# Causal mask of an attention layer: added by VectorE instead of by a TensorE matmul

**Profiler page.** One profiled execution on the slowest core, in us unless ns is written; L12 is line 12 of the kernel. 1 busy time (PEld: TensorE's weight loads), 2 busy tenths in 40 slices (PEclk: granted clock), 3 DMA queues, 4 the chain that ended last, 5 costly groups with the idle time before them and its releaser, 6 DMA issues.

```text
span 977.0 us, 19145 instructions
## 1 busy us (share of the span) xinstructions
PE 922.5 (94%) x6340; PEld 806.6 (83%) x6340; DVE 755.5 (77%) x2139; ACT 477.9 (49%) x1098; POOL 566.5 (58%) x335
## 2 busy tenths in 40 slices
PE   5989999999999999999999999999999999989997
PEld 3868878887988888888888788879888888878886
DVE  7888887889887887888788878898878888753222
ACT  4755544545354545554555445453545555532332
POOL 4896798078915793379607980779157991012223
PEclk9999999999999999999999999999999999999999
DMA  6400010000100010001000100001000000000111
GB/s 223 124 1 2 25 39 1 1 0 24 38 1 0 24 38 1 0 24 38 1 0 24 38 1 1 0 24 38 1 0 24 0 1 13 1 22 12 43 43 55
DMA packets 20697, 23.16 MB, mean 24 GB/s; under 512 B 1600, under 2 KB 18336, under 8 KB 20640
## 3 DMA queue, kind: packets, MB, share of 16 engines
q1 hardware_dynamic: 20640, 22.57, 7.2%
HBM read 15.75 MB, written 2.10 MB: 18 GB/s over the span
## 4 chain that ended last, share of the span: by engine, by line
PE 70%; DVE 19%; ACT 6%; issue 4%; DMA 0%; ACTq 0%; DVEq 0%
PE cb L1045 8%; PE cb L1055 7%; PE pj L889 7%; PE pj L891 7%; PE pj L890 7%; PE sx L889 5%; DVE attT_lo L785 4%; PE sx L891 4%; PE sx L890 4%; PE sx L935 3%; PE sx L1076 3%; PE tr L1063 3%; ACT attT_hi L393 3%; DVE sig L697 3%; PE tr L1076 2%
## 5 line engine op out<-in xcount | busy, mean ns | idle before, releaser
L347 POOL TENSOR_SCALAR hit<-idx_now,lut_bc 128x576 f32<-128x576 int32 x128 | 296.1, 2313 | 9.4
L352 POOL TENSOR_TENSOR w_acc<-w_acc,hit 128x576 f32<-128x576 f32 x128 | 182.7, 1427 | 13.1
L338 POOL TENSOR_TENSOR w_lo<-w_raw,w_hi 128x512 fp32r<-128x512 f32 x24 | 30.8, 1283 | 198.5 <-ACT w_hi L393 198.3
L393 ACT ACTIVATE v<-pj 128x512 f32<-128x512 f32 x64 | 38.4, 599 | 185.4 <-PE pj L891 185.4
L758 DVE SCALAR_TENSOR_TENSOR att_mem<-cb,r_den,beta 64x128 f32<-64x128 f32 x384 | 117.0, 344 | 4.2
L889 PE MATMUL pj<-xT_hi,w_hi 128*128 128x512 f32 x256 | 112.4, 439 | 2.3 <-DVE xT_lo L648 1.8
L386 POOL TENSOR_TENSOR hT_lo<-h_f,hT_hi 128x512 fp32r<-128x512 f32 x24 | 32.3, 1352 | 124.6 <-ACT hT_hi L393 124.6
L1055 PE MATMUL cb<-mem,sig 128*128 128x129 f32 (+1 forms) x768 | 102.9, 276 | 0.0
L891 PE MATMUL pj<-xT_hi,w_lo 128*128 128x512 f32 x256 | 102.3, 399 | 0.0
L890 PE MATMUL pj<-xT_lo,w_hi 128*128 128x512 f32 x256 | 101.2, 395 | 0.0
L1055 PEld LDWEIGHTS cb<-mem,sig 128*128 128x128 f32 (+1 forms) x768 | 89.7, 173 | 3.9
(11 more groups left out here) (132 smaller groups left out, 2361.9 us busy)
## 6 DMA issues: line engine op xcount, KB each, us to landing
idx_now<-looked SPq DMA_DIRECT2D x8, 288.0 KB, 2.4
looked<-w_acc SPq DMA_DIRECT2D x8, 288.0 KB, 2.4
xn<-in_L_attn_x SPq DMA_DIRECT2D x4, 512.0 KB, 8.8
w_raw<-in_L_attn_Wk SPq DMA_DIRECT2D x8, 256.0 KB, 2.6
w_raw<-in_L_attn_Wq SPq DMA_DIRECT2D x8, 256.0 KB, 3.2
w_raw<-in_L_attn_Wv SPq DMA_DIRECT2D x8, 256.0 KB, 3.7
xn<-in_L_attn_Wo SPq DMA_DIRECT2D x1, 2048.0 KB, 8.5
x_in<-in_L_attn_x SPq DMA_DIRECT2D x16, 128.0 KB, 2.6
```

The costliest lines, as they stand in the source:

```text
L347: nc.gpsimd.tensor_scalar(hit[:, k % 2, :], idx_now[:, :], float(k), lut_bc[:, k:k + 1], ALU.is_equal, ALU.mult).then_inc(hit_done, 1)
L352: nc.gpsimd.tensor_tensor(w_acc[:, :], w_acc[:, :], hit[:, k % 2, :], ALU.add).then_inc(acc_done, 1)
L393: return nc.scalar.activation(dst, src, ACT.Copy)
```

**Timings so far.**

- median of 3 timed runs: 980.26 us (979.15 to 983.12)
- span of the profiled execution, first to last instruction: 977.0 us
- TensorE matmul busy: 922.5 us, 94%
- VectorE busy: 755.5 us, 77%
- GpSimd busy: 566.5 us, 58%
- ScalarE busy: 477.9 us, 49%
- mean granted TensorE clock, of full speed: 0.998
- chain that ended last: TensorE 70%, VectorE 19%, ScalarE 6%, issue 4%

**Task.**

```
xn = layernorm(x)                       # x: 8 x 256 x 256
q, k, v = xn @ Wq, xn @ Wk, xn @ Wv     # 16 heads of 128; segments of 64 tokens
for each segment (a scan over 4 of them):
    scores  = q @ k^T / sqrt(128);  scores = where(causal_mask, scores, -inf)
    att_dot = softmax(scores) @ v
    att_mem = sigma(q) @ mem / (sigma(q) @ z)          # sigma = elu + 1
    delta   = v - sigma(k) @ mem / (sigma(k) @ z)
    mem, z  = mem + sigma(k)^T @ delta, z + sum(sigma(k))
    out     = (sigmoid(beta) * att_mem + (1 - sigmoid(beta)) * att_dot) @ Wo
return x + out * silu(ffn(xn))          # ffn: gated, weights looked up in a table of 16
```

**Patch.** VectorE adds the mask to the scores on their way from PSUM (sx) into the buffer of the probabilities (prob, in SBUF). The maximum waits for that addition and reads prob, the exponentials read prob and write it in place. TensorE no longer multiplies an identity with the mask into the bank; each block of scores starts its own accumulation.

```diff
+        masked = sem("masked")
...
             def softmax_exp(w, h):
                 act.wait_ge(max_done, 2 * w + h + 1)
                 for k in range(TPB):
-                    done = nc.scalar.activation(prob[:, h, k, :], sx[h][:, k * P:(k + 1) * P], ACT.Exp,
+                    done = nc.scalar.activation(prob[:, h, k, :], prob[:, h, k, :], ACT.Exp,
                                                 bias=s_negmax[:, h, k:k + 1])
                 done.then_inc(prob_done, 1)
...
             def softmax_max(w, h):
                 dve.wait_ge(s_done, 2 * w + h + 1)
-                nc.vector.reduce_max(s_negmax[:, h, :], sx[h][:, :].rearrange("p (k t) -> p k t", t=P), AX.X,
-                                     negate=True).then_inc(max_done, 1)
+                nc.vector.tensor_tensor(prob[:, h], sx[h][:, :].rearrange("p (k t) -> p k t", t=P),
+                                        mask_b[:, :].unsqueeze(1).to_broadcast((P, TPB, P)), ALU.add)\
+                    .then_inc(masked, 1)
+                dve.wait_ge(masked, 2 * w + h + 1)
+                nc.vector.reduce_max(s_negmax[:, h, :], prob[:, h], AX.X, negate=True).then_inc(max_done, 1)
...
                 out_ = sx[h]
-                mm(out_[:, :].rearrange("p (k t) -> p k t", t=P), ident_b[:, :],
-                   mask_b[:, :].unsqueeze(1).to_broadcast((P, TPB, P)), start=True, stop=False)
                 for k in range(TPB):
                     done = mm(out_[:, k * P:(k + 1) * P], q_raw[:, h, k * P:(k + 1) * P],
-                              k_raw[:, h, k * P:(k + 1) * P], start=False, stop=k == TPB - 1)
+                              k_raw[:, h, k * P:(k + 1) * P], start=True, stop=True)
                 done.then_inc(s_done, 1)
```

**Forecast.** At each step's end VectorE, almost without a gap, was taken to set the pace while TensorE waits. Odd steps 22 us plus even steps 6 us made 28: 980 + 28 = 1008 us; predicted 1007, 8 in 10 between 995 and 1019.

**Outcome.** Run time went up by 1.7%.

The kernel after takes 997.75 us (median of 4 executions, 995.54 to 999.46), the kernel before 979.70 us (4 executions, 978.46 to 983.12): ratio 1.0174, 95% interval 1.0152 to 1.0196, that is 18 us more. The time lies in the predicted range, near its lower end.

The account below looks back on a forecast made before the run.

Parts of the forecast that it names:

- Even steps: End of steps with even t: one addition before the exponentials, less 0.23 us earlier scores; 0.6 or 0.2 us longer, 6 us.
- Odd steps: End of the 16 steps with odd t: VectorE is the chain, so 1.4 of its added 1.5 us comes through, 22 us.
- In odd steps TensorE's saving only lengthens its waits.: Steps with odd t: dropping mask matmuls, 0.46 us a step on TensorE, shortens nothing because VectorE is the chain.

**Why the prediction was right in direction and too high.**

**What bounds the kernel.** Attention runs in 32 steps, eight for each block number t from 0 to 3; at the end of a step TensorE waits for VectorE's attT_lo, the low part of the transposed result. The prediction said that at the end of a step TensorE, though busy 94% of the time, waits for VectorE, so that work added to VectorE comes through. That held. The main cause of the slowdown is the addition on VectorE at the end of each step: 0.68 us, 0.72 us from start to start, 64 times. With the addition made and the mask matmul kept, the kernel took 999.88 us against 979.93, ratio 1.0190 (1.0153 to 1.0228); with the matmul taken away and no addition, 975.30, ratio 0.9953 (0.9932 to 0.9975). With the addition written back into PSUM, so that maximum and exponentials read what they always read, it took 994.47: it is the addition, and only a little the new place of the data.

**Even steps, forecast 0.6 us longer at t of 2 and 0.2 us at t of 0.** Measured 0.59 and 0.04, between the starts of one step and the next. The first addition stands between scores and exponentials, TensorE's scores come 0.23 us earlier without the mask matmul, and the second addition runs while VectorE would wait for ScalarE anyway. One term was left out: exponentials that read SBUF took 1.28 us for four, and 1.15 us from PSUM, which is 0.1 us in the step. So the good number at t of 2 is in part luck: the prediction's addition less the earlier scores made 0.5 us, and what brought the step to 0.6 was the exponentials, which it had left as they were. The Trainium skill, Perfetto Trace Analysis, section Optimizing Scalar/DVE Operations, gives ScalarE a dearer access to SBUF than to PSUM (about 93 ns against 51); the trace agrees in direction and size, with the four instructions 0.13 us longer together and started 0.29 us apart instead of 0.25.

At t of 0 the end of the step waits for ScalarE's second pair of attT_hi, which hardly moved: before, ScalarE waited 0.54 us for TensorE's transposes ahead of it, and the later exponentials used that wait up. Timeline of the kernel before, then of the kernel after:

```profile
477.71 1.11 ACT L393 ACTIVATE attT_hi<-tr 128x256 fp32r<-128x256 f32 x2 [0.54 <-PE tr L1095]
```

```profile
490.00 1.97 ACT L394 ACTIVATE attT_hi<-tr 128x256 fp32r<-128x256 f32 x4
```

Counted from the step's start, the last attT_hi ends at 25.13 us before and 25.04 after.

**Odd steps, forecast "say 1.4 us" longer: the step that failed.** Measured 0.71 us at t of 1 and 0.19 at t of 3. The prediction took VectorE, at the end of these steps, as working almost without a gap, and let nearly all of both additions through. At t of 1 the gaps were small but there. Timeline of the kernel before, VectorE at the end of such a step:

```profile
500.04 1.19 DVE L785 TENSOR_TENSOR attT_lo<-tr,attT_hi 128x256 fp32r<-128x256 f32 x2 [0.16 <-ACT attT_hi L393]
...
501.57 1.15 DVE L785 TENSOR_TENSOR attT_lo<-tr,attT_hi 128x256 fp32r<-128x256 f32 x2 [0.35 <-ACT attT_hi L393]
```

The kernel after, the same place:

```profile
513.16 0.68 DVE L706 TENSOR_TENSOR prob<-sx,mask_b 128x512 f32<-128x512 f32 x1
...
514.48 2.23 DVE L789 TENSOR_TENSOR attT_lo<-tr,attT_hi 128x256 fp32r<-128x256 f32 x4
```

VectorE had waited twice for ScalarE's attT_hi, 0.16 and 0.35 us. ScalarE's work did not move by as much as VectorE's, so the additions used up both waits; and four instructions without idle time between them took 2.23 us where two pairs took 1.19 and 1.15. Of 1.44 us (twice 0.72), 0.5 us was swallowed by waits and some 0.2 us by closer succession; 0.7 us came through.

At t of 3 another kind of wait swallowed more: VectorE's sum of att, which reads two tensors from SBUF, had stood still until a sum of GpSimd was over (1.59 us instead of 0.69). Delayed by the first addition, it met only the rest of GpSimd's sum and took 0.86: 0.73 us of wait for 0.72 us of addition. Earlier in the step three instructions on sig meet another of GpSimd's sums. Timeline of the kernel before, then of the kernel after:

```profile
539.82 1.87 DVE L697 SCALAR_TENSOR_TENSOR sig<-e_x,r_x 128x128 f32<-128x128 f32 x3
```

```profile
554.40 1.61 DVE L698 SCALAR_TENSOR_TENSOR sig<-e_x,r_x 128x128 f32<-128x128 f32 x3
```

From start to start of VectorE's instructions in this pair of steps, the two additions cost 1.43 us; the sum of att gives back 0.73, sig 0.27, and the waits and closer succession at attT_lo 0.28. What is left is 0.15 us, and the step grew by 0.17.

With GpSimd's sums cut from 576 to 8 columns this sum of att took 0.69 us and the step shrank by 1.1 us before and 1.0 after; the difference rose from 0.19 to 0.32 us only, as GpSimd's clearing of its accumulator, which was not cut, still held the kernel before up in one place by 0.58 us. So the meetings with GpSimd are shown; that t of 3 would cost the 0.7 us of t of 1 without any of them is not. The Trainium skill, SBUF — State Buffer, section SBUF: two separate sides, describes such an exclusive lock between GpSimd and a VectorE instruction with two SBUF inputs, against any GpSimd instruction that reads SBUF; the 1.59 us agree with it. One measurement differs and decides here: of the sums of att in the kernel before, the 22 that began within one of GpSimd's sums took 1.58 to 1.94 us, but the 23 that began within its tensor_scalar (hit), which reads SBUF too, took 0.69 to 0.76.

**"In odd steps TensorE's saving only lengthens its waits."** Right once the addition is there: at t of 1 the step takes 23.39 us without the matmul and 23.42 with it, at t of 3 24.35 and 24.26. In even steps the prediction had given it 0.23 us, and there the kernel with matmul and addition is 0.25 (t of 0) and 0.26 us (t of 2) longer a step than the kernel after, since the scores come earlier without the matmul. Taken alone, with neither matmul nor addition, it was worth 0.43 us at t of 1 as well.

**The sum.** 28 us were forecast from the steps, and the steps gave 8 x 1.53 = 12.2 us. The other 6 of the 18 us came from where the prediction had nothing, for the most part the first four steps. So it is in part luck that the time lies in the predicted range (995 to 1019 us): with the regular steps alone it would be about 992 us, and two errors partly cancelled. The 6 us are not explained in full; an extra of 2.5 us over its regular steps shows in the kernel with no mask at all too.

**What to carry to other kernels.**

Moving an operation from a busy matmul engine to another engine is worth what it takes off the chain less what it adds there: before pricing it, follow the second half of the stage on the receiving engine and list its idle times one by one, since each small wait for a third engine swallows added work before the end moves. Do it for each kind of step: the same trade, 1.44 us of VectorE for 0.46 us of TensorE, cost 0.04, 0.71, 0.59 and 0.19 us in four kinds of steps here. A wait that ends at another engine's fixed time, as the sum of att behind GpSimd's sum, pays for delays up to its length.

**What the runs showed of the hardware.**

The mask addition, with one operand in PSUM and one in SBUF, was never held up by GpSimd: the 64 took 677 to 693 ns. Timeline of the kernel after, one that began within a sum of GpSimd:

```profile
144.46 1.88 POOL L353 TENSOR_TENSOR w_acc<-w_acc,hit 128x576 f32<-128x576 f32 x1
144.97 0.68 DVE L706 TENSOR_TENSOR prob<-sx,mask_b 128x512 f32<-128x512 f32 x1
```

The sum of att, with both operands in SBUF, was held up by GpSimd's sums and not by its tensor_scalar. Timeline of the kernel before, one that began within that tensor_scalar and took its usual time:

```profile
548.18 2.21 POOL L347 TENSOR_SCALAR hit<-idx_now,lut_bc 128x576 f32<-128x576 int32 x1
...
548.83 0.69 DVE L779 TENSOR_TENSOR att<-att,att_mem 128x512 f32<-128x512 f32 x1
```

The granted clock of TensorE was 0.998 of full speed on average in the profile before and 0.989 after; over all executions with a clock on record it was 0.992 to 0.998 before and 0.989 to 0.993 after. Busy times by stretch (columns: TensorE, weight loads, VectorE, ScalarE, GpSimd, then granted clock, DMA share and GB/s), kernel after, early in the first step:

```profile
44.00:53.60 9.60, 7.11 (x51) 6.07 (x49) 8.89 (x22) 6.02 (x13) 8.85 (x8) 1.00 0.04 9
53.70:60.40 6.70, 6.62 (x27) 5.84 (x28) 6.32 (x21) 0.00 (x0) 6.30 (x4) 0.50 0.01 2
60.50:70.00 9.50, 8.01 (x50) 6.33 (x48) 6.88 (x13) 6.81 (x17) 8.91 (x6) 1.00 0.00 0
```

The clock fell to 1.2 GHz there, after a wait of TensorE of 1.89 us before 52.30; in the profile of the kernel before the same place had a wait of 1.66 us and kept 2.4 GHz. It is not the addition's doing alone, and not that wait's: the kernel before with GpSimd's sums cut to 8 columns, which has no addition, had the same wait of 1.66 us (before 50.36), fell to 0.50 from 51.7 to 58.4 all the same, and its first step took 28.87 us against 27.09 in the profile before. The kernel with no mask at all was at 1.2 GHz there too, from 53.9 to 57.3 us.

Of the 20.7 us between the spans of the two profiles, 6.9 lie in the first four steps, where regular steps make 1.5; 1.6 lie ahead of them and 1.0 behind the start of the last step. Against the kernel before, the measured time exceeds what the regular steps make by 5.9 us in the kernel after, 4.1 with matmul and addition, 3.8 with the addition in place, and 2.5 with no mask at all, so part of the extra needs no addition. Single executions of the kernel before took 979.07 us at a mean clock of 0.998 and 982.44 to 985.17 at 0.992; those of the kernel after at 0.991 to 0.993 took 995.54 to 998.12, about 13 us more. So an estimate is that some 5 of the 18 us go with the lower clock. Why the clock fell was not tested: how much of the 6 us outside the regular steps belongs to the change stays open. A share of it does not: in the profile after, the first step's update starts 1.6 us later than before (39.88 against 38.26 us), and that profile's clock had been at 0.50 from 26.4 to 29.7 us, ahead of the first addition at 34.0 us.
